# Attention and expert stage on eight cores: longer warming, an earlier copy of turned queries, values before queries, later weight pieces

## The chip, the cores and the metric

The kernel runs as one program on all 8 NeuronCores of one Trainium2 chip (cores 0 to 3 are one die, 4 to 7 the other). No core talks to another. The metric is the device time in microseconds of the slowest core. The engines are called TensorE (PE in the profile), ScalarE (ACT), VectorE (DVE), GpSimd (POOL) and SyncE (SP).

## The reference

For x of shape (4, 256, 512), with layernorms without weights:

```
a = attention(layernorm(x))          # 32 heads of 128, causal, 8 key/value heads behind a latent of 256 + 256
x = x + layernorm(a @ Wo.T)
y = shared_expert(h) + sum of the top 2 of 16 experts(h),  h = layernorm(x)   # silu(gate) * up, then down
x = x + layernorm(y)
```

All is float32. Keys and values come from a down projection to latents and an up projection; each key/value head serves four query heads.

## The kernel before, in words

Each core has one batch half: 128 query tokens (`OWN`) and all 256 tokens of its batch as keys. Every core reads all weights, some 36 MB, in the order of `STREAM` through six raw slots; SyncE issues the DMAs. float32 precision is had from faster fp32r matmuls: a weight *piece* (128x1024, or 128x512 for the first ones) is copied by ScalarE to a rounded high part (`cut_hi`, the helper `cut` on ScalarE, L843) and VectorE subtracts it from the raw piece to give the low part (`cut_lo`, L600). Activations are split the same way. A product is then three matmuls, hi*hi, lo*hi and hi*lo (helpers `three` and `three_each`, lines L314 to L325). Pieces are cut in one fixed order on both engines, counted in `n_cut`.

Start: TensorE runs `keep_warm(WARM_START)` on an identity matrix while x lands and is normalised, transposes the normalised x (`turn_x`, L350), runs `keep_warm(WARM_FIRST)`, and then `latents()` (L314 to L316), which needs the first cut pieces of w_lat. Each of the warming matmuls is plain float32 128x128 and shows as two instructions (L342). Then follow the queries of group 0, keys, scores of group 0, queries of group 1, values.

Attention goes over 8 groups of 4 heads (`for i in range(NG)`). In round i TensorE transposes the probabilities of group i (`turn_probs`), in rounds 0 and 1 makes two more groups of keys (`late_keys`, L397), projects half of an earlier group through w_o (`project`, into psW), makes the scores of group i+1 (L434, L435, from `q_turned`), applies the probabilities to the values (`attend`, L465 to L470; the last two matmuls need `pT_lo`), makes the queries of group i+2 (into psQ), in rounds 0 and 1 one more quarter of the values (`values`, L422, into psW), projects the rest, and transposes the new queries (`turn_queries`, L377, into psX).

ScalarE's order in a round, written out by hand: copy of the transposed probabilities `pT_high`, `late_k_out` in rounds 0 and 1, two pieces, four exponentials of group i+1, `o_high`, `q_out` (psQ to q_sb), in rounds 0 and 1 `v_high`, the other two pieces, and `q_turn_out` (psX to q_turned), on which the next scores wait. VectorE's: `pT_low`, row maxima of group i+1, two pieces, normalising of the probabilities, `o_low`, `v_low`, the other two pieces. How many pieces a round cuts is `pieces_to(TO_CUT[i]) - n_cut`: four each in all eight rounds, 44 in all. The project of group 0 is the first user of psW after the values and waits for `v_lo_done` 4.

After the last `project` (L321 to L325 into psW) come a layernorm (L604 to L736), transposes of x1 (L531), and the expert stage, a loop over `PAIRS` = 10 pairs of experts: gate and up product of pair u+1, transpose of the hidden values of pair u (`turn_hidden`, L560), down product of pair u-1. Ahead of the loop ScalarE cuts one piece and two more, VectorE one. In pair u VectorE computes `hidden(u)` (L780, L788), cuts half of the pieces then due by `FFN_TO_CUT[u]` (rounded up), computes `hidden_low(u)`, and cuts the rest; with pair 0 and pair 1 it has the router's selection as well (`choose`, `combine`, L759 to L770).

Of the kernel before, what the change touches and what calls it, by code (L numbers as in the profile page):

```python
# [30 lines left out]
NG, HPG, D = 8, 4, 128  # L31
# [59 lines left out]
def pieces_to(what):  # L91

    return sum(c <= AT[what] for c, _ in PIECES)
# [3 lines left out]

TO_CUT = [("o", i) for i in range(NG - 3)] + [("o", NG - 2), ("gu", 0), ("gu", 2)]
FFN_TO_CUT = [("gu", 3)] + [("dn", u) for u in range(1, PAIRS - 2)] + [("dn", PAIRS - 1)] * 2
WARM_START, WARM_FIRST, WARM_MIDDLE = 9, 8, 11  # L100


def build_program(nc, x, mask_in, w_q, w_lat, w_k, w_v, w_o, w_gate, w_gu, w_dn, out):
    dram = {"q": w_q, "o": w_o, "gu": w_gu, "dn": w_dn, "lat": w_lat, "k": w_k, "v": w_v}

    with ExitStack() as top:
# [205 lines left out]
        def _(pe):  # L312
# [21 lines left out]
            def whole(what, cols):  # L334

                pe.wait_ge(whole_landed[what], 16)
                return w_whole[what][:, cols]
# [17 lines left out]
            def queries(g, chs=range(CH)):  # L355
                if g:

                    pe.wait_ge(q_sb_done, g)
                if g in (2, 3):

                    pe.wait_ge(k_done, 2 * g + 2)

                pe.wait_ge(xT_hi_done, 1)
                for c in chs:
                    term = (xT_hi[:, c, 0:OWN], xT_lo[:, c, 0:OWN],
                            weights(AT["q", g], slice(c * QUARTER, (c + 1) * QUARTER)))
                    mm = three_each(psQ[:], [term], (xT_lo_done, 1), c == 0, c == CH - 1)
                    if c == CH - 1:
                        mm.then_inc(q_mm, 1)
# [38 lines left out]
            def late_keys(g):  # L408

                pe.wait_ge(q_sb_done, g // 2)  # L410
                for j in range(2):
                    keys(g + j, psQ[:, j * S:(j + 1) * S])

            def values(n):

                t, half = n % 2, n // 2
                if n >= 2:

                    pe.wait_ge(v_lo_done, n)
                for c in range(UPC):  # L420
                    at = c * NG * D + half * QUARTER
                    mm = nc.tensor.matmul(bank_v[n], lat[:, 1, c, t * P:(t + 1) * P],  # L422
                                          whole("v", slice(at, at + QUARTER)), start=c == 0, stop=c == UPC - 1)
                mm.then_inc(v_mm, 1)

            def scores(g):

                pe.wait_ge(q_done, g + 1)
                pe.wait_ge(k_done, g + 1)
                if g:  # L430
                    pe.wait_ge(score_max, 4 * g)
                for pair in range(2):
                    heads = slice(2 * pair, 2 * pair + 2)
                    nc.tensor.matmul(psS[:, pair, EARLY], q_turned[:, 0, heads, :], k_t[:, g, 0:P], start=True, stop=True)  # L434
                    nc.tensor.matmul(psS[:, pair, LATE], q_turned[:, 1, heads, :], k_t[:, g, :], start=True,  # L435
                                     stop=True).then_inc(score_mm, 1)

            def turn_probs(g):


                pe.wait_ge(prob_done, 4 * g + 4)
                if g:
                    pe.wait_ge(pT_lo_done, g)
                else:
                    pe.wait_ge(k_done, 4)
                for pair in range(2):
                    to = pair * P
                    nc.tensor.transpose(psT[:, 0, to:to + P], probs[:, pair, 0:P], ident[:])
                    nc.tensor.transpose(psT[:, 0, 2 * P + to:3 * P + to], probs[:, pair, P:2 * P], ident[:])
                    mm = nc.tensor.transpose(psT[:, 1, to:to + P], probs[:, pair, 2 * P:3 * P], ident[:])  # L450
                mm.then_inc(pT_mm, 1)

            def attend(g):
                pe.wait_ge(pT_hi_done, g + 1)
                if g:

                    pe.wait_ge(o_lo_done, g)

                if g % 4 == 0:
                    pe.wait_ge(v_lo_done, 2 * (g // 4) + 2)  # L460
                at = slice(g * D, (g + 1) * D)

                tiles = ((psO[:], slice(0, 4 * P)), (psO[:, 2 * P:4 * P], slice(4 * P, 6 * P)))
                for t, (dst, cols) in enumerate(tiles):
                    nc.tensor.matmul(dst, v_hi[:, t, at], pT_hi[:, cols], start=t == 0, stop=False)  # L465
                    nc.tensor.matmul(dst, v_lo[:, t, at], pT_hi[:, cols], start=False, stop=False)

                pe.wait_ge(pT_lo_done, g + 1)
                for t, (dst, cols) in enumerate(tiles):
                    mm = nc.tensor.matmul(dst, v_hi[:, t, at], pT_lo[:, cols], start=False, stop=t == 1)  # L470
                mm.then_inc(o_mm, 1)

            def project(g, heads):

                pe.wait_ge(o_hi_done, g + 1)
                if g == 0:

                    pe.wait_ge(v_lo_done, 4)
                mm = three_each(psW[:], [(o_hi[g % 3][:, h, :], o_lo[g % 3][:, h, :],
                                          weights(AT["o", g], slice(h * QUARTER, (h + 1) * QUARTER))) for h in heads],  # L480
                                (o_lo_done, g + 1), g == 0 and 0 in heads, g == NG - 1 and HPG - 1 in heads)
                if HPG - 1 in heads:
                    mm.then_inc(w_mm, 1)
# [19 lines left out]
            for i in range(NG):  # L503
                before, behind = PROJECTED[i]
                turn_probs(i)
                if i < 2:
                    late_keys(2 * i + 4)
                for g in before:
                    project(g, (0, 1))
                if i + 1 < NG:  # L510
                    scores(i + 1)
                attend(i)
                if i + 2 < NG:
                    queries(i + 2)
                if i < 2:
                    values(i + 2)
                for g in behind:
                    project(g, (2, 3) if g in before else range(HPG))
                if i + 2 < NG:
                    turn_queries(i + 2)  # L520
            project(NG - 1, range(HPG))

# [69 lines left out]
        def _(dve):  # L592
            n_cut, n_stat = [0], [0]
# [111 lines left out]


            for i in range(NG):
                todo = pieces_to(TO_CUT[i]) - n_cut[0]
                pT_low(i)
                if i + 1 < NG:  # L710
                    row_max(i + 1)
                cut(min(2, todo))
                if i + 1 < NG:
                    normalise_probs(i + 1)
                o_low(i)
                if i < 2:
                    v_low(i + 2)
                cut(todo - min(2, todo))
# [79 lines left out]
            for u in range(PAIRS):  # L798
                todo = pieces_to(FFN_TO_CUT[u]) - n_cut[0]
# [9 lines left out]
                if u == N_SHARED_PAIRS - 1:  # L809
# [7 lines left out]
                    todo = ahead  # L817
# [21 lines left out]
        def _(act):  # L839
            n_cut = [0]  # L840
# [39 lines left out]
            def v_high(n):  # L880
                high(v_mm, n + 1, v_hi[:, n % 2, n // 2 * QUARTER:(n // 2 + 1) * QUARTER], bank_v[n], v_hi_done)
# [7 lines left out]
            def q_turn_out(g):  # L889
                act.wait_ge(qT_mm, g + 1)  # L890
                if g:

                    act.wait_ge(score_mm, 2 * g)
                copy(q_turned[:], psX[:].rearrange("p (h e q) -> p e h q", h=HPG, e=2)).then_inc(q_done, 1)
# [8 lines left out]
            def pT_high(g):  # L903
                high(pT_mm, g + 1, pT_hi[:], psT[:].rearrange("p a b -> p (a b)")[:, 0:6 * P], pT_hi_done)

            def o_high(g):
                if g >= 3:

                    act.wait_ge(w_mm, g - 2)
                high(o_mm, g + 1, o_hi[g % 3][:].rearrange("p h (e q) -> p h e q", e=2),  # L910
                     psO[:].rearrange("p (e h q) -> p h e q", e=2, h=HPG), o_hi_done)
# [25 lines left out]


            for i in range(NG):
                todo = pieces_to(TO_CUT[i]) - n_cut[0]  # L940
                pT_high(i)
                if i < 2:
                    late_k_out(2 * i + 4)
                cut(min(2, todo))
                if i + 1 < NG:
                    exponentials(i + 1)
                o_high(i)
                if i + 2 < NG:
                    q_out(i + 2)
                if i < 2:  # L950
                    v_high(i + 2)
                cut(todo - min(2, todo))
                if i + 2 < NG:
                    q_turn_out(i + 2)
            cut(1)

# [21 lines left out]
            for u in range(PAIRS):  # L978
                todo = pieces_to(FFN_TO_CUT[u]) - n_cut[0]
# [86 lines left out]
```

## Time and profile before

| | us |
|---|---|
| median of 3 runs | 180.25 |
| lowest and highest of them | 163.03, 180.42 |
| the profiled execution's own time | 163.28 |
| its span, core 7, the slowest | 161.5 |
| spans of the cores | 158.8 to 161.5 |
| TensorE busy on core 7 | 151.3 (94%) |
| VectorE busy | 135.2 (84%) |
| ScalarE busy | 114.6 (71%) |

The time of an execution is that of the slowest core and holds 1.8 us around its span. Busy shares are sums over the whole span: which engine sets the pace changes with the stage. In timeline rows the columns are start (us from the start of the span), duration (us), engine, line, operation, output and inputs with their shapes, how many instructions were merged, and in brackets the idle time ahead with what ended it. A piece's busy time is a little longer than the distance from its start to the next start.

### The profile page before, as it was taken

Reading aid. Unit: us, or ns where it says so; the run is one execution under the profiler, and the core shown is the slowest. Engines: PE = TensorE matmul, PEld = TensorE weight load, DVE = VectorE, ACT = ScalarE, POOL = GpSimd, SP = SyncE. Lnnn points to the kernel's source line nnn. Section 1 sums busy time; section 2 is a strip of 40 time slices with the busy share of each in tenths; the row PEclk is TensorE's granted clock in tenths of the full one; section 3 lists DMA queues with packets and bytes.
Section 4 is the critical chain, followed back from the end, with each engine's and each line's share of the span. In section 5 each row is a group of like instructions: output and inputs, shape, how many; then the busy total and the mean of one; then the engine's idle time right before and its main releaser. Section 6 shows DMA issues by size and latency. Waiting matters only on the chain.

```text
span 161.5 us, 2462 instructions; the slowest of 8 cores (158.8 to 161.5 us)
## 1 busy us (share of the span) xinstructions
PE 151.3 (94%) x816; PEld 126.2 (78%) x816; DVE 135.2 (84%) x321; ACT 114.6 (71%) x212; POOL 3.6 (2%) x12
## 2 busy tenths in 40 slices
PE   6849999999999999999999999999999999999980
PEld 6739978588677588888888888796877888888870
DVE  2846816599699799989989899999599999999944
ACT  3344747789699789889797988983555887777600
POOL 1200000000000000000000000011000000000001
PEclk9995999999999999999999999999999999999996
DMA  6799999999957856666767364576409489994001
GB/s 142 152 377 350 311 342 332 339 347 333 343 211 260 256 185 193 235 246 217 254 235 260 130 237 158 203 203 248 130 0 308 114 346 277 282 307 190 0 4 65
DMA packets 6636, 36.83 MB, mean 228 GB/s; under 512 B 864, under 2 KB 1248, under 8 KB 3040
## 3 DMA queue, kind: packets, MB, share of 16 engines
q1 hardware_dynamic: 6480, 36.54, 67.8%
q8 instruction: 7, 0.11, 0.3%
q10 hardware_dynamic: 144, 0.13, 0.2%
q14 instruction: 5, 0.04, 0.1%
HBM read 36.41 MB, written 0.26 MB: 227 GB/s over the span
## 4 chain that ended last, share of the span: by engine, by line
PE 71%; DVE 15%; DMA 5%; ACT 4%; issue 3%; SPq 0%; DVEq 0%; ACTq 0%
DVE cut_lo L600 9%; PE psQ L322 6%; PE psQ L325 6%; PE psQ L321 6%; PE psS L321 5%; DMA raw<-w_lat 5%; PE psS L325 5%; PE psS L322 5%; PE psS L435 4%; PE psW L422 3%; ACT cut_hi L843 3%; PE psS L434 2%; PE psW L321 2%; PE psT L397 2%; PE psW L322 2%
## 5 line engine op out<-in xcount | busy, mean ns | idle before, releaser
L600 DVE TENSOR_TENSOR cut_lo<-raw,cut_hi 128x1024 fp32r<-128x1024 f32 (+1 forms) x68 | 76.2, 1155 | 10.8 <-ACT cut_hi L843 10.7
L843 ACT ACTIVATE cut_hi<-raw 128x1024 fp32r<-128x1024 f32 (+1 forms) x68 | 65.2, 1005 | 4.5 <-DMA raw<-w_lat 2.2
L900 ACT ACTIVATE probs<-probs,nmax 128x128 f32<-128x128 f32 (+1 forms) x32 | 14.2, 445 | 4.8 <-DVE nmax L663 4.7
L321 PE MATMUL psS<-cut_hi,xT_hi 128*128 128x512 f32 x40 | 16.1, 402 | 0.1
L322 PE MATMUL psS<-cut_lo,xT_hi 128*128 128x512 f32 x40 | 15.8, 395 | 0.0
L325 PE MATMUL psS<-cut_hi,xT_lo 128*128 128x512 f32 x40 | 15.5, 396 | 0.0
L321 PE MATMUL psW<-cut_hi,o_hi 128*128 128x512 f32 x32 | 13.1, 411 | 0.4 <-issue 0.4
L321 PE MATMUL psQ<-cut_hi,xT_hi 128*128 128x512 f32 x32 | 12.8, 400 | 0.0
L322 PE MATMUL psQ<-cut_lo,xT_hi 128*128 128x512 f32 x32 | 12.6, 394 | 0.0
L322 PE MATMUL psW<-cut_lo,o_hi 128*128 128x512 f32 x32 | 12.6, 394 | 0.0
L325 PE MATMUL psQ<-cut_hi,xT_lo 128*128 128x512 f32 x32 | 12.6, 393 | 0.0
L843 ACT ACTIVATE hid_hi<-psT 128x256 fp32r<-128x256 f32 x10 | 3.9, 385 | 11.0 <-PE psT L560 11.0
L342 PE MATMUL psX<-ident 128*128 128x128 f32 x56 | 8.6, 321 | 1.6 <-POOL ident L299 1.6
L325 PE MATMUL psW<-cut_hi,o_lo 128*128 128x512 f32 x32 | 9.7, 393 | 0.0
L659 DVE CUSTOM_DVE_ANT_0 probs<-psS,mask 128x128 f32<-128x128 f32 (+1 forms) x32 | 9.6, 353 | 0.0
L342 PEld LDWEIGHTS psX<-ident 128*128 128x128 f32 x56 | 8.3, 235 | 1.6 <-POOL ident L299 1.6
L435 PE MATMUL psS<-k_t,q_turned 128*128 128x256 f32 x32 | 9.6, 380 | 0.0
L325 PEld LDWEIGHTS psS<-cut_hi,xT_lo 128*128 128x128 f32 x40 | 7.4, 188 | 1.9 <-DVE xT_lo L625 0.2
L321 PEld LDWEIGHTS psS<-cut_hi,xT_hi 128*128 128x128 f32 x40 | 7.5, 188 | 1.6 <-ACT xT_hi L843 0.3
L322 PEld LDWEIGHTS psS<-cut_lo,xT_hi 128*128 128x128 f32 x40 | 7.5, 188 | 1.4
L671 DVE TENSOR_SCALAR probs<-probs,rinv 128x128 f32<-128x128 f32 (+1 forms) x32 | 8.1, 315 | 0.3
L625 DVE TENSOR_TENSOR pT_lo<-psT,pT_hi 128x768 fp32r<-128x768 f32 x8 | 7.6, 950 | 0.0
(159 smaller groups left out, 312.8 us busy)
## 6 DMA issues: line engine op xcount, KB each, us to landing
raw<-w_gu SPq DMA_DIRECT2D x10, 1024.0 KB, 5.3
raw<-w_q SPq DMA_DIRECT2D x8, 1024.0 KB, 15.6
raw<-w_o SPq DMA_DIRECT2D x8, 1024.0 KB, 5.2
raw<-w_dn SPq DMA_DIRECT2D x10, 512.0 KB, 5.5
raw<-w_lat SPq DMA_DIRECT2D x2, 512.0 KB, 8.9
w_k_raw<-w_k SPq DMA_DIRECT2D x1, 1024.0 KB, 13.5
w_v_raw<-w_v SPq DMA_DIRECT2D x1, 1024.0 KB, 17.6
x_own<-x SPq DMA_DIRECT2D x1, 256.0 KB, 2.6
```

Source lines behind the costliest of these rows:

```text
L321: nc.tensor.matmul(dst, hi_l, hi_r, start=start and n == 0, stop=False)
L322: nc.tensor.matmul(dst, hi_l, lo_r, start=False, stop=False)
L325: mm = nc.tensor.matmul(dst, lo_l, hi_r, start=False, stop=stop and n == len(pairs) - 1)
L342: nc.tensor.matmul(psX[:, 0:P], ident[:], ident[:], start=True, stop=True)
L422: mm = nc.tensor.matmul(bank_v[n], lat[:, 1, c, t * P:(t + 1) * P], whole("v", slice(at, at + QUARTER)), start=c == 0, stop=c == UPC - 1)
L435: nc.tensor.matmul(psS[:, pair, LATE], q_turned[:, 1, heads, :], k_t[:, g, :], start=True, stop=True).then_inc(score_mm, 1)
L600: nc.vector.tensor_tensor(cut_piece(cut_lo, c, q), raw_piece(c, q), fp(cut_piece(cut_hi, c, q)), ALU.subtract).then_inc(cut_done, 1)
L625: nc.vector.tensor_tensor(dst, src, fp(hi), ALU.subtract).then_inc(done, by)
L659: nc.vector.tensor_tensor_reduce(out=probs[:, pair, cols], in0=psS[:, pair, cols], in1=mask[:, cols], scale=float(D) ** -0.5, scalar=-3e38 ...
L671: nc.vector.tensor_scalar(p, p, rinv[:, i:i + 1], None, ALU.mult).then_inc(prob_done, 1)
L843: return nc.scalar.activation(dst, src, ACT.Copy)
L900: nc.scalar.activation(p, p, ACT.Exp, bias=nmax[:, i:i + 1], accum_out=rsum[:, i:i + 1]).then_inc(exp_done, 1)
```

## The change

The constants of the warming go from 9 and 8 to 11 and 13 matmuls; the third is as before. In round 0 the copy of the turned queries of group 2 goes ahead of the two pieces on ScalarE. In round 1 TensorE makes the values before the queries of group 3 (and ScalarE copies them in that order), and the turning of these queries goes to round 2, behind `turn_probs` on TensorE and behind `pT_high` on ScalarE. Rounds 6 and 7 cut to one piece less than before, on both engines: round 6 cuts three, round 7 four, so the piece that was last in round 7 and each after it comes one place later. Nothing else changes; the same matmuls, copies and DMAs are issued.

```diff
--- before.py
+++ after.py
@@ -97,7 +97,7 @@
 
 TO_CUT = [("o", i) for i in range(NG - 3)] + [("o", NG - 2), ("gu", 0), ("gu", 2)]
 FFN_TO_CUT = [("gu", 3)] + [("dn", u) for u in range(1, PAIRS - 2)] + [("dn", PAIRS - 1)] * 2
-WARM_START, WARM_FIRST, WARM_MIDDLE = 9, 8, 11
+WARM_START, WARM_FIRST, WARM_MIDDLE = 11, 13, 11
 
 
 def build_program(nc, x, mask_in, w_q, w_lat, w_k, w_v, w_o, w_gate, w_gu, w_dn, out):
@@ -503,6 +503,8 @@
             for i in range(NG):
                 before, behind = PROJECTED[i]
                 turn_probs(i)
+                if i == 2:
+                    turn_queries(3)
                 if i < 2:
                     late_keys(2 * i + 4)
                 for g in before:
@@ -510,13 +512,15 @@
                 if i + 1 < NG:
                     scores(i + 1)
                 attend(i)
+                if i == 1:
+                    values(3)
                 if i + 2 < NG:
                     queries(i + 2)
-                if i < 2:
-                    values(i + 2)
+                if i == 0:
+                    values(2)
                 for g in behind:
                     project(g, (2, 3) if g in before else range(HPG))
-                if i + 2 < NG:
+                if i + 2 < NG and i != 1:
                     turn_queries(i + 2)
             project(NG - 1, range(HPG))
 
@@ -705,7 +709,7 @@
 
 
             for i in range(NG):
-                todo = pieces_to(TO_CUT[i]) - n_cut[0]
+                todo = pieces_to(TO_CUT[i]) - n_cut[0] - (i >= NG - 2)
                 pT_low(i)
                 if i + 1 < NG:
                     row_max(i + 1)
@@ -937,20 +941,25 @@
 
 
             for i in range(NG):
-                todo = pieces_to(TO_CUT[i]) - n_cut[0]
+                todo = pieces_to(TO_CUT[i]) - n_cut[0] - (i >= NG - 2)
                 pT_high(i)
+                if i == 2:
+                    q_turn_out(3)
                 if i < 2:
                     late_k_out(2 * i + 4)
                 cut(min(2, todo))
                 if i + 1 < NG:
                     exponentials(i + 1)
                 o_high(i)
+                if i == 1:
+                    v_high(3)
                 if i + 2 < NG:
                     q_out(i + 2)
-                if i < 2:
-                    v_high(i + 2)
+                if i == 0:
+                    v_high(2)
+                    q_turn_out(2)
                 cut(todo - min(2, todo))
-                if i + 2 < NG:
+                if i >= 2 and i + 2 < NG:
                     q_turn_out(i + 2)
             cut(1)
 
```

## Rows read from the trace of the kernel before

**Rows 1.** Page, chain that ended last, by engine

```profile
PE 71%; DVE 15%; DMA 5%; ACT 4%; issue 3%; SPq 0%; DVEq 0%; ACTq 0%
```

**Rows 2.** Spans and mean granted clock of three cores

```profile
core 0: 158.8 us, clock 0.991
...
core 2: 159.8 us, clock 0.994
...
core 7: 161.5 us, clock 0.981
```

**Rows 3.** Timeline of TensorE, first latent matmul on core 0, core 2 and core 7

```profile
10.48 0.36 PE L314 MATMUL psS<-xT_hi,cut_hi 128*128 128x256 f32 x1 [0.74 <-DVE cut_lo L600]
...
11.34 0.37 PE L314 MATMUL psS<-xT_hi,cut_hi 128*128 128x256 f32 x1
...
11.60 0.36 PE L314 MATMUL psS<-xT_hi,cut_hi 128*128 128x256 f32 x1 [2.29 <-DVE cut_lo L600]
```

**Rows 4.** Timeline of TensorE, warming: start (core 7), second stretch (core 0, core 2)

```profile
1.56 4.02 PE L342 MATMUL psX<-ident 128*128 128x128 f32 x18 [1.56 <-POOL ident L299]
...
7.79 1.95 PE L342 MATMUL psX<-ident 128*128 128x128 f32 x16
...
8.34 3.24 PE L342 MATMUL psX<-ident 128*128 128x128 f32 x16
```

**Rows 5.** Windows, core 7: stretch, its length, PE busy (count), PEclk, DMA share, GB/s

```profile
13.00:14.00 1.00, 1.00 (x7) 0.50 1.05 385
...
16.00:17.00 1.00, 1.00 (x11) 1.00 1.05 299
```

**Rows 6.** Timeline of TensorE, core 7, around scores of group 2

```profile
46.12 0.49 PE L434 MATMUL psS<-k_t,q_turned 128*128 128x128 f32 x2 [0.24 <-ACT q_turned L843]
...
48.25 0.52 PE L470 MATMUL psO<-pT_lo,v_hi 128*128 128x512 f32 x2
```

**Rows 7.** Timeline of ScalarE, core 7, rounds 0 to 2

```profile
43.59 2.00 ACT L843 ACTIVATE cut_hi<-raw 128x1024 fp32r<-128x1024 f32 x2
45.49 0.59 ACT L843 ACTIVATE q_turned<-psX 128x512 f32<-128x512 f32 x1
...
55.70 0.59 ACT L843 ACTIVATE q_turned<-psX 128x512 f32<-128x512 f32 x1
56.17 0.81 ACT L843 ACTIVATE pT_hi<-psT 128x768 fp32r<-128x768 f32 x1
56.86 2.02 ACT L843 ACTIVATE cut_hi<-raw 128x1024 fp32r<-128x1024 f32 x2
```

**Rows 8.** Timeline of VectorE, core 7, round 0 to 1

```profile
44.67 2.36 DVE L600 TENSOR_TENSOR cut_lo<-raw,cut_hi 128x1024 fp32r<-128x1024 f32 x2 [0.26 <-ACT cut_hi L843]
46.95 0.95 DVE L625 TENSOR_TENSOR pT_lo<-psT,pT_hi 128x768 fp32r<-128x768 f32 x1
```

**Rows 9.** Timeline of TensorE, core 7, round 2

```profile
54.73 0.47 PE L321 MATMUL psW<-cut_hi,o_hi 128*128 128x512 f32 x1 [0.37 <-issue]
...
56.34 0.49 PE L434 MATMUL psS<-k_t,q_turned 128*128 128x128 f32 x2
```

**Rows 10.** Timeline of TensorE, core 7, last round and second hidden transpose

```profile
102.23 0.62 PE L470 MATMUL psO<-pT_lo,v_hi 128*128 128x512 f32 x2 [0.27 <-DVE pT_lo L625]
...
120.30 0.44 PE L560 MATMUL psT<-ident,hid 128*128 128x128 f32 x2
```

**Rows 11.** Timeline of VectorE, core 7, from the last group to pair 2

```profile
107.22 0.69 DVE L604 BATCH_NORM_STATS2 bn<-psW 128x6 f32<-128x512 f32 x1
...
115.82 0.48 DVE L780 SCALAR_TENSOR_TENSOR hid<-silu,rstd,psS 128x256 f32<-128x256 f32 x1 [1.15 <-ACT silu L962]
116.22 1.22 DVE L600 TENSOR_TENSOR cut_lo<-raw,cut_hi 128x1024 fp32r<-128x1024 f32 x1
...
119.77 0.47 DVE L780 SCALAR_TENSOR_TENSOR hid<-silu,rstd,psS 128x256 f32<-128x256 f32 x1
...
124.24 0.60 DVE L788 SCALAR_TENSOR_TENSOR hid<-silu,comb,psS 128x128 f32<-128x128 f32 x2
```

## The prediction

> **What bounds the kernel now.** I read the chain that ended last, the cores with their clocks, each engine's timeline stage by stage on core 7, the start on all cores, and the windows where the clock was low. The chain is TensorE for 71% and VectorE for 15% [rows 1]: the reader is to see that the change can pay only where TensorE waits or runs slowly, and in the stretch from round 6 to the second expert pair, where VectorE leads. The page is of core 7, 161.5 us, while core 0 has 158.8 [rows 2]. The start explains that. The first latent matmul begins at 10.48 on core 0, 11.34 on core 2 and 11.60 on core 7 [rows 3]. From there to the end of the span are 148.3, 148.5 and 149.9 us. So the end follows the start of the latents one for one, and core 7 has 1.5 us more. Those stand in its windows: from 13 to 14 us it ran 7 matmuls of this shape at a granted clock of 0.50, from 16 to 17 us 11 at 1.00 [rows 5]. These are the levels of 1.2 and 2.4 GHz. Ahead of the fall TensorE had been idle for 2.29 us [rows 3]; on core 0, which waited 0.74 us, no such fall is seen.
>
> **Sum for the warming.** Start: 18 instructions took 4.02 us from 1.56 [rows 4], 0.22 each, so two more matmuls, four instructions, add 0.9 us and end near 6.5 instead of 5.6. On the cores the first transpose began between 5.9 and 6.6 (when x was normalised), so it comes 0 to 0.6 us later. Behind it the splitting of x moves as much, but ScalarE there waits for w_lat (to 10.09 on core 7), which hides it; without that cover it would cost up to 0.6.
> Second stretch: 16 instructions took 1.95 us on core 0 and 3.24 on core 2 [rows 4], where TensorE was still at the low pace; 0.12 and 0.20 each. Five more matmuls are ten instructions: 1.2 or 2.0 us. At the high pace it begins near 8.0 and ends near 11.1 on every core. A core whose weights came early, as core 0, starts its latents at 11.1 instead of 10.48: 0.6 later, but it had 2.7 us in hand against core 7. Core 7 is bound by its weights, 11.60, with an idle time of 0.5 instead of 2.29 us ahead; I take it that its clock does not fall. That is -1.5 on the slowest core. Both ends: 0 if the clock falls as before, -2.0 if the slowest core is one that starts at 11.1 at full clock.
> Core 2 is the case against. It had no idle time ahead of its latents: the warming itself, at the low pace, held them to 11.34. By the same row ten more instructions, at the high pace that it had by then reached, move it to 12.5; if it stayed low to the end of the warming, to 13.4.
> The Trainium skill, page "TensorE: Matmul & The Clock Gate", section on the HAM clock gate, says that the throttled state is the default and activity releases it. By it the unbroken first stretch should bring every core up, and core 2's case would go; the trace agrees in that cores 0 and 7 were up in the second stretch, but core 2 after the same 18 instructions was not.
>
> **Sum for the turned queries of group 2.** Scores of group 2 waited 0.24 us for q_turned [rows 6], which ScalarE copied at 45.49 behind two pieces that took from 43.59 to 45.49 [rows 7]. Ahead of them the copy is done near 44.1, and scores start at 45.7, when the late keys are through: -0.4. ScalarE has the same work; but both pieces come one copy, 0.47 us, later. VectorE waited for just these (0.26 idle), and its transposed low probabilities start when they end, at 46.95 [rows 8]. They now start at 47.4 and end at 48.4, and the last matmuls of `attend`, which began at 48.25 [rows 6], begin at 48.4. So the 0.4 is lost again there, with 0.2 on top: +0.2, between -0.4 (if VectorE made the time up) and +0.5.
>
> **Sum for values ahead of queries.** Both orders take TensorE to about the same time, 53.1 before and 53.3 with the 0.2. Before, project of group 0 waited 0.37 us (for `v_lo_done`) and began at 54.73 [rows 9]; the values are now copied long before, so that wait goes, and project can begin near 54.5. But the next wait is worse. Scores of group 3 began at 56.34, just behind the project [rows 9], with q_turned copied from 55.70 to 56.29 [rows 7]. ScalarE's chain was: values copied when TensorE was through, two pieces, q_turned. Now it is: q_sb copied when TensorE is through, two pieces, pT_hi, q_turned. One copy more stands ahead of it: pT_hi, 0.69 us from 56.17 to the next start at 56.86 [rows 7]. So q_turned is ready at 56.29 + 0.69 + 0.2 = 57.2, the project is over at 56.1, and TensorE waits 1 us. Scores, `attend` and the queries of group 4 come 0.9 later, the 0.2 above included. From there to round 7 the timeline shows no idle TensorE, so nothing gives it back. Ends: -0.4 (the project's wait gone and no new one) and +1.0 (all of the pT_hi and the q_turned copies in front, less the wait saved). I take +0.9 for both reorderings together.
>
> **Sum for the later pieces.** Round 6 cuts one piece less, so VectorE reaches pT_lo of group 7 earlier; TensorE's wait of 0.27 for it goes [rows 10]. VectorE's last piece before the layernorm ended at 107.22, where the statistics began [rows 11], while TensorE's last project was through at 107.0. Both gains together let the statistics start near 106.8: -0.4. All up to `hidden(0)`, at 115.82 behind 1.15 us of waiting for silu [rows 11], moves with it; that wait holds no piece, since the one ahead of the router is still one. Then VectorE has two pieces where it had one, before `choose` and `hidden_low`: 1.13 us more (the piece of 1.22 less overlap). It is not idle between 116.22 and `hidden(1)` at 119.77, for which TensorE's transpose waited until 120.30 [rows 10, 11], nor up to `hidden(2)` at 124.24. So pair 1's transpose comes at 120.30 - 0.4 + 1.1 = 121.0. From pair 2 on TensorE sets the pace and keeps the 0.7. ScalarE takes the piece in a wait of 1.9 us for the transpose, at no cost. The slots of SyncE's DMAs come free one piece later around 105; its next transfer is needed many us later: 0. Ends: -0.4 (the piece found idle time) and +1.1 (no gain ahead): I take +0.7, since both rows show VectorE without idle time.
>
> Sum: -1.5 + 0.9 + 0.7 = +0.1 on the slowest core, span 161.6. The profiled execution took 163.28 for 161.5, so the forecast is **163.4 us**. The median of the three runs, 180.25, lies 17 us above the lowest, 163.03; my sum holds for an execution like the profiled one and the lowest, and says nothing on what made the other two longer.
>
> **Rivals.**
> A core comes up late through the longer warming. Place: second stretch on a core like core 2, of which there were three (2, 3, 5) with no idle time ahead of the latents. It decides when latents there start after 11.6. For it: they were at the low pace up to the latents. Against: the idle time ahead of their transposes, 0.6 to 0.8 us, is now filled. Start 12.5, span 12.5 + 148.4 + 0.9 + 0.7 = 162.5, time 164.3; at worst 13.4 and 165.2. This is the slower side.
> The reorderings are free. ScalarE's q_turned is not late, or VectorE makes the time up: +0.9 becomes -0.2, time 162.3. For it: ScalarE has some 0.5 us idle in each round. Against: that idle lies ahead of q_out, behind which the chain begins.
> The later piece pays. It lands in idle time of VectorE, -0.4 instead of +0.7: 162.3. Against: the rows show none.
> The clock falls all the same, after 0.5 us of idle: the change does not do what its warming is for, and 164.9 follows. Against: core 0, 0.74 us idle and no fall.
>
> **How the numbers follow.** Forecast 0.45 (its own range 162.8 to 164.0), late core 0.2, free reorderings 0.12, paying piece 0.1, clock falls 0.08, both gains together (161.2) 0.05. The range 161.9 to 165.0 leaves out the last, part of the worst start, and what I have not seen. About 2%, 3.3 us, is what a measurement of this kernel can tell from no change: faster asks for less than 160.0, slower for more than 166.5. No case reaches either; I give 0.03 and 0.03 for their combinations.
>
> **What would show it.** In the profile after: latents at 11.0 to 11.2 on most cores and no clock of 0.50 behind them; scores of group 2 without a wait, and idle time ahead of the last matmuls of `attend`; 0.9 to 1.1 us of idle TensorE ahead of the scores of group 3, with pT_hi between the pieces and q_turned on ScalarE; no wait ahead of the project of group 0; statistics 0.4 earlier against the last project; 1.1 us idle ahead of the transpose of pair 1. From the latents to the end 150.0 us on a core at full clock, against 148.4. The prediction is wrong if this distance stays at 148.4 or less, or if a core starts its latents after 12.

## The result, and the profile after

The kernel after takes 1.0075 times the time of the kernel before (95% interval 1.004 to 1.0109), some 1.2 us on 163: slower, and by less than 2%. The forecast was 163.4 us, 0.1 us slower, in a range of 161.9 to 165.0; the median of 22 executions is 167.12, against 164.44 before. Both medians hold executions in which some cores ran for a while at a lower granted clock, and the ratio leaves these out; in the profiled one (167.09 us) four cores did so from about 125 us on, so the rows below are of core 0, which did not.

The cores after, with their spans and mean clocks:

```profile
core 0: 161.5 us, clock 0.991
...
core 7: 161.6 us, clock 0.991
```

These answer to 158.8 and 161.5 in [rows 2]: what was the fastest core before has lost 2.7 us, and what was the slowest has lost nothing. The start on core 0, on TensorE's timeline: both stretches of warming, and the first latent matmul.

```profile
1.56 4.32 PE L342 MATMUL psX<-ident 128*128 128x128 f32 x22 [1.56 <-POOL ident L299]
...
8.15 3.07 PE L342 MATMUL psX<-ident 128*128 128x128 f32 x26
11.02 0.36 PE L314 MATMUL psS<-xT_hi,cut_hi 128*128 128x256 f32 x1
```

The second stretch takes 3.07 us at the high pace, and the latents follow it without idle time, at 11.02 against 10.48 [rows 3, 4]. On all eight cores they start between 10.47 and 11.29, and every second stretch takes 3.07 us. The first stretch takes 4.31 to 5.06 us, where it took 4.02 to 4.21 before: on six of the eight cores it grew by less than the 0.9 us of the forecast, and on six the transposes behind it still waited 0.39 to 0.94 us (0.81 on core 0). From the latents to the end core 0 takes 161.5 - 11.0 = 150.5 us; before it took 148.3, and 150.0 was forecast. (On core 1, whose latents start first, at 10.47, it is 151.2.)

Now TensorE of core 0 in rounds 1 and 2:

```profile
43.61 0.38 PE L434 MATMUL psS<-k_t,q_turned 128*128 128x128 f32 x2
...
46.33 0.62 PE L470 MATMUL psO<-pT_lo,v_hi 128*128 128x512 f32 x2 [0.56 <-DVE pT_lo L629]
...
52.64 0.48 PE L321 MATMUL psW<-cut_hi,o_hi 128*128 128x512 f32 x1
...
55.30 0.49 PE L434 MATMUL psS<-k_t,q_turned 128*128 128x128 f32 x2 [1.02 <-ACT q_turned L847]
```

The waits ahead of the scores of group 2 [rows 6] and of the project of group 0 [rows 9] are gone. In their place stand 0.56 us ahead of the last matmuls of `attend` and 1.02 us ahead of the scores of group 3. What they wait for is on ScalarE and VectorE of the same core:

```profile
41.49 0.59 ACT L847 ACTIVATE q_turned<-psX 128x512 f32<-128x512 f32 x1
41.96 2.00 ACT L847 ACTIVATE cut_hi<-raw 128x1024 fp32r<-128x1024 f32 x2
...
51.57 0.60 ACT L847 ACTIVATE q_sb<-psQ 128x512 f32<-128x512 f32 x1 [1.10 <-PE psQ L325]
52.06 2.00 ACT L847 ACTIVATE cut_hi<-raw 128x1024 fp32r<-128x1024 f32 x2
53.96 0.80 ACT L847 ACTIVATE pT_hi<-psT 128x768 fp32r<-128x768 f32 x1
54.65 0.60 ACT L847 ACTIVATE q_turned<-psX 128x512 f32<-128x512 f32 x1
```

```profile
43.05 2.36 DVE L604 TENSOR_TENSOR cut_lo<-raw,cut_hi 128x1024 fp32r<-128x1024 f32 x2 [0.74 <-ACT cut_hi L847]
45.33 0.95 DVE L629 TENSOR_TENSOR pT_lo<-psT,pT_hi 128x768 fp32r<-128x768 f32 x1
```

VectorE's wait for the first piece is 0.74 us instead of 0.26 [rows 8]: the 0.47 us copy that now stands ahead of it. In round 2 pT_hi stands between the pieces and q_turned, as [rows 7] show them the other way round. The later part, on VectorE and then TensorE of core 0:

```profile
105.86 0.69 DVE L608 BATCH_NORM_STATS2 bn<-psW 128x6 f32<-128x512 f32 x1
...
114.46 0.48 DVE L784 SCALAR_TENSOR_TENSOR hid<-silu,rstd,psS 128x256 f32<-128x256 f32 x1 [1.15 <-ACT silu L971]
114.86 2.35 DVE L604 TENSOR_TENSOR cut_lo<-raw,cut_hi 128x1024 fp32r<-128x1024 f32 x2
...
119.55 0.47 DVE L784 SCALAR_TENSOR_TENSOR hid<-silu,rstd,psS 128x256 f32<-128x256 f32 x1
```

```profile
100.83 0.56 PE L470 MATMUL psO<-pT_lo,v_hi 128*128 128x512 f32 x2
...
120.08 0.44 PE L564 MATMUL psT<-ident,hid 128*128 128x128 f32 x2 [1.09 <-DVE hid L784]
```

From the statistics to `hidden(0)` it is 8.60 us as before [rows 11], from `hidden(0)` to `hidden(1)` 5.09 instead of 3.95: one piece. TensorE's wait of 0.27 for pT_lo in the last round is gone, and 1.09 stands ahead of the transpose of pair 1, where [rows 10] show 120.30 without one.

### The profile page after: what moved, and what is told of

Same layout as the page of the kernel before. It is cut to its first block, busy times and chain, and to the rows that moved or that the text cites. A ratio compares the mean times of both kernels' runs of the same rounds, so it can differ in the third digit from the quotient of the medians.

```text
span 165.2 us, 2490 instructions; the slowest of 8 cores (161.5 to 165.2 us)
## 1 busy us (share of the span) xinstructions
PE 154.8 (94%) x830; PEld 130.0 (79%) x830; DVE 136.1 (82%) x321; ACT 114.0 (69%) x212; POOL 3.6 (2%) x12
## 4 chain that ended last, share of the span: by engine, by line
PE 74%; DVE 12%; DMA 5%; ACT 4%; issue 2%; SPq 0%; DVEq 0%; ACTq 0%
DVE cut_lo L604 7%; PE psQ L325 6%; PE psQ L322 6%; PE psQ L321 6%; DMA raw<-w_lat 5%; PE psS L321 5%; PE psS L325 5%; PE psS L322 5%; PE psS L435 4%; PE psW L422 3%; PE psW L321 3%; PE psW L325 3%; PE psW L322 3%; PE psT L397 2%; PE psS L434 2%
## 5 line engine op out<-in xcount | busy, mean ns | idle before, releaser
L321 PE MATMUL psS<-cut_hi,xT_hi 128*128 128x512 f32 x40 | 17.0, 424 | 0.1
L322 PE MATMUL psS<-cut_lo,xT_hi 128*128 128x512 f32 x40 | 16.7, 418 | 0.0
L325 PE MATMUL psS<-cut_hi,xT_lo 128*128 128x512 f32 x40 | 16.4, 418 | 0.0
L342 PE MATMUL psX<-ident 128*128 128x128 f32 x70 | 10.0, 308 | 1.6 <-POOL ident L299 1.6
L342 PEld LDWEIGHTS psX<-ident 128*128 128x128 f32 x70 | 9.7, 223 | 1.6 <-POOL ident L299 1.6
L325 PEld LDWEIGHTS psS<-cut_hi,xT_lo 128*128 128x128 f32 x40 | 8.2, 206 | 1.9 <-DVE xT_lo L629 0.2
L321 PEld LDWEIGHTS psS<-cut_hi,xT_hi 128*128 128x128 f32 x40 | 8.3, 207 | 1.7 <-ACT xT_hi L847 0.3
L322 PEld LDWEIGHTS psS<-cut_lo,xT_hi 128*128 128x128 f32 x40 | 8.2, 206 | 1.3
L847 ACT ACTIVATE q_sb<-psQ 128x512 f32<-128x512 f32 x8 | 4.8, 596 | 5.5 <-PE psQ L325 5.5
```

Source lines behind the costliest of these rows:

```text
L321: nc.tensor.matmul(dst, hi_l, hi_r, start=start and n == 0, stop=False)
L322: nc.tensor.matmul(dst, hi_l, lo_r, start=False, stop=False)
L325: mm = nc.tensor.matmul(dst, lo_l, hi_r, start=False, stop=stop and n == len(pairs) - 1)
L342: nc.tensor.matmul(psX[:, 0:P], ident[:], ident[:], start=True, stop=True)
L847: return nc.scalar.activation(dst, src, ACT.Copy)
```

## The experiments

All ratios are against the kernel before on the same chip. "Distance" is a core's span less the start of its first latent matmul; I take it from cores at full clock and leave out those whose latents start before 10.5, for a reason that the first experiment shows. In the kernel before it is 148.3 to 148.6 on the seven cores without a fall of the clock. A "fall" is a stretch at the lower clock level at the start. One like that of core 7 [rows 5] brings a core's mean clock to about 0.989. Where the profiled cores with a fall have 0.981 to 0.985, a low clock behind the last matmul is added, which costs nothing: core 0 of the kernel before has its 0.991 from there alone, with windows at 0.50 from 157 us on. So I count the executions with a core at a mean of 0.990 or less.

**The four parts alone.** Longer warming:

```diff
-WARM_START, WARM_FIRST, WARM_MIDDLE = 9, 8, 11
+WARM_START, WARM_FIRST, WARM_MIDDLE = 11, 13, 11
```

> Kernel before with 11 and 13 warming matmuls, nothing else. Theory 1 (reorderings and pieces cost, the warming does not): latents start at 11.0 to 11.3 on every core, from there to the end 148.4 us as before, no core with a clock of 0.50 behind the start; time 0 to 1.5 us below before, as the slowest core no longer has its late start. Theory 2 (the longer warming itself makes the kernel slower, since it puts a floor under the start of the latents): time 0.5 to 1 us above before.

Ratio 0.9982 (0.9958 to 1.0005): at best some 0.3 us faster, and no difference is within the interval. Theory 2 falls. The slowest core, averaged over the executions compared, has 160.0 us against 160.2. The latents start between 10.59 and 11.23, on six cores earlier than the 11.0 that was expected. The distance is 148.4 to 148.6 on five of the cores and 148.9 on two, but 149.4 on core 3:

```profile
core 0: 159.0 us, clock 0.992
...
core 3: 160.0 us, clock 0.992
```

Their first matmuls start at 10.64 and 10.59, so the start no longer tells them apart. ScalarE's pieces on core 0, and then on core 3, do:

```profile
12.90 1.15 ACT L843 ACTIVATE cut_hi<-raw 128x512 fp32r<-128x512 f32 x2 [1.28 <-DMA raw<-w_q]
...
14.29 1.15 ACT L843 ACTIVATE cut_hi<-raw 128x512 fp32r<-128x512 f32 x2 [2.29 <-DMA raw<-w_q]
```

The first pieces of w_q come 1.4 us later on core 3, and its span is 1.0 us longer; the first scores already come 1.1 us later there, counted from the latents (22.40 - 10.59 against 21.37 - 10.64). So the end follows the start of the latents only until the next weights are what is late. This is a second bound that the eight cores of the profile before did not show, and a reason why an earlier start pays less than one for one. No start time marks it sharply: core 2 starts at 10.60 and has 148.4.

The copy of the turned queries of group 2 ahead of the pieces:

```diff
                 if i < 2:
                     v_high(i + 2)
+                if i == 0:
+                    q_turn_out(2)
                 cut(todo - min(2, todo))
-                if i + 2 < NG:
+                if i + 2 < NG and i != 0:
                     q_turn_out(i + 2)
```

> Kernel before with only the copy of the turned queries of group 2 ahead of the two pieces on ScalarE. Theory 1 (the wait moves to the last matmuls of attend in round 1, and VectorE's cover is gone): the 0.24 us ahead of the scores of group 2 goes, 0.4 to 0.6 us appears ahead of the last attend matmuls, from the latents to the end 148.4 plus 0.2 to 0.4. Rival (VectorE makes it up later): 148.0 to 148.4.

Ratio 1.0012 (0.9984 to 1.0039), distance 148.7 to 149.3, some 0.3 to 0.5 us more. TensorE of core 1:

```profile
46.49 0.62 PE L470 MATMUL psO<-pT_lo,v_hi 128*128 128x512 f32 x2 [0.56 <-DVE pT_lo L625]
```

The wait is the same 0.56 as in the kernel after; the one ahead of the scores is gone. Theory 1 holds, the rival does not.

Values ahead of queries, with the turning in round 2 on both engines (the two hunks of the change in rounds 1 and 2, without the copy of group 2):

> Kernel before with only the values ahead of the queries of group 3 and the turning moved to round 2 on both engines. Theory 1 (one copy more stands ahead of q_turned): 0.7 us of idle time or more ahead of the scores of group 3, no wait ahead of the project of group 0, from the latents to the end 148.4 plus 0.7. Rival (with the other copy left where it was there is slack): plus 0.2 or less.

Ratio 1.0035 (0.9994 to 1.0076), which alone does not tell it from no change; distance 149.1 to 149.3: 0.8 more. TensorE of core 1:

```profile
51.98 0.48 PE L321 MATMUL psW<-cut_hi,o_hi 128*128 128x512 f32 x1
...
54.65 0.49 PE L434 MATMUL psS<-k_t,q_turned 128*128 128x128 f32 x2 [1.04 <-ACT q_turned L847]
```

The 1.04 us stand there without the other copy; theory 1 holds.

Pieces one place later:

```diff
-                todo = pieces_to(TO_CUT[i]) - n_cut[0]
+                todo = pieces_to(TO_CUT[i]) - n_cut[0] - (i >= NG - 2)
```

> Kernel before with only the pieces one place later from round 6 on. Theory 1 (a piece moves from a stretch where it cost 0.4 into one where it costs all of its 1.13): statistics 0.4 us earlier, 1.1 us idle ahead of the transpose of pair 1, from the latents to the end 148.4 plus 0.7 to 0.9. Rival (it finds idle time): 148.0.

Ratio 1.0041 (1.0014 to 1.0069), distance 149.0 to 149.3: 0.8 more, as theory 1 has it. TensorE of core 1:

```profile
118.65 0.44 PE L560 MATMUL psT<-ident,hid 128*128 128x128 f32 x2 [1.09 <-DVE hid L780]
```

The four ratios together are -0.18 + 0.12 + 0.35 + 0.41 = +0.70%, against +0.75% for the whole change. Each has an interval of 0.2 to 0.4 points to either side, so this alone proves little. The timelines tell more. These are the starts, counted from each core's first latent matmul, on cores whose scores of group 0 all come 10.73 to 10.74 us behind it:

| | last matmuls of `attend`, round 1 | scores of group 3 | statistics | `hidden(1)` |
|---|---|---|---|---|
| before, core 4 | 35.12 | 43.21 | 94.10 | 106.65 |
| e_turn2, core 4 | 35.31 | 43.51 | 94.41 | 106.97 |
| e_values, core 3 | 35.12 | 43.96 | 94.88 | 107.42 |
| e_pieces, core 3 | 35.13 | 43.21 | 93.73 | 107.41 |
| after, core 0 | 35.31 | 44.28 | 94.84 | 108.53 |

At `hidden(1)` the three parts alone are 0.32, 0.77 and 0.76 us late, 1.85 together, and the whole change is 1.88 late. The parts add.

**The change without its warming:** the kernel after with 9 and 8.

> Kernel after with the warming of before (9 and 8). Theory 1 (the parts add and the warming is worth 0.2 to 0.4 us on the slowest core): from the latents to the end 150.5 us as after, 1.0% slower than before, falls of the clock on some core in one of three to four executions. Rival (the warming is what makes the kernel after slower): 0.3% slower than before or less.

Ratio 1.0062 (1.0038 to 1.0087), distance 150.3 to 150.5. The rest of the change is what is slower; the rival falls. It sits below the 1.0% of theory 1, and below the 1.0075 with the warming: the intervals overlap, so no worth of the warming shows here. One of the six executions had a fall (a core at 162.4 us and 0.989).

**Where each cost sits.** If it is the pT_hi copy and the second piece ahead of q_turned that cost, putting q_turned between the pieces must free the scores of group 3:

```diff
-                cut(todo - min(2, todo))
+                if i == 1:
+                    cut(1)
+                    q_turn_out(3)
+                    cut(1)
+                else:
+                    cut(todo - min(2, todo))
```

> Kernel before with the values ahead of the queries of group 3 and the turning on TensorE in round 2, but ScalarE copies the turned queries between its two pieces, ahead of pT_high. Theory 1 (the loss came from the copy of pT_hi and the second piece standing ahead of q_turned): no wait ahead of the scores of group 3 and none ahead of the project of group 0; from the latents to the end 148.1 to 148.4 us against 149.2 with pT_high ahead. Rival (values ahead of queries cost by themselves, by the later q_sb): 148.8 or more.

There is no ratio with an interval, from too few executions; the distance is 148.5 to 148.8 on the cores at full clock, where 148.1 to 148.4 was expected. The scores wait no more. But TensorE of core 1 shows the wait at another place, and VectorE shows why:

```profile
56.67 0.62 PE L470 MATMUL psO<-pT_lo,v_hi 128*128 128x512 f32 x2 [0.46 <-DVE pT_lo L629]
```

```profile
53.09 1.23 DVE L604 TENSOR_TENSOR cut_lo<-raw,cut_hi 128x1024 fp32r<-128x1024 f32 x1 [1.12 <-ACT cut_hi L847]
54.52 1.23 DVE L604 TENSOR_TENSOR cut_lo<-raw,cut_hi 128x1024 fp32r<-128x1024 f32 x1 [0.21 <-ACT cut_hi L847]
55.66 0.95 DVE L629 TENSOR_TENSOR pT_lo<-psT,pT_hi 128x768 fp32r<-128x768 f32 x1
```

Each copy that ScalarE takes ahead of a piece comes out on VectorE as a later pT_lo. The cause of e_values is confirmed, since the loss shrinks from 0.8 to about 0.2 (`hidden(1)` at 106.84 on core 4, counted as in the table), but my figure missed: even the better order wins nothing against the kernel before.

If the later piece cost because it stood where VectorE is never idle, it must be free in the 1.15 us ahead of `hidden(0)`:

```diff
             route()
+            cut(1)
```

(in VectorE's program, on top of the edit of e_pieces)

> Kernel before with the later pieces of rounds 6 and 7, and one of the two pieces that VectorE then has behind hidden(0) put into its 1.15 us of waiting for silu ahead of it. Theory 1 (the later pieces cost because the added one stood where VectorE is never idle): the gain of 0.4 at the statistics stays, transpose of pair 1 without a wait, from the latents to the end 147.8 to 148.1 against 149.2 with the piece behind. Rival (the late pieces cost at another place, as in their DMAs or on ScalarE): 148.8 or more.

Distance 148.0 to 148.2 (148.4 on core 1, whose clock fell at the start), 1.1 us less than with the piece behind, and 0.3 less than before: theory 1, though at and just past the upper end of its 147.8 to 148.1. The ratio, 1.0011 (0.9965 to 1.0058) from two executions, says nothing. VectorE of core 3: the piece has taken the place of the wait for silu.

```profile
111.66 1.23 DVE L600 TENSOR_TENSOR cut_lo<-raw,cut_hi 128x1024 fp32r<-128x1024 f32 x1
112.81 0.47 DVE L780 SCALAR_TENSOR_TENSOR hid<-silu,rstd,psS 128x256 f32<-128x256 f32 x1
```

**Which stretch of warming does what.** Only the first longer (11, 8), and only the second (9, 13):

> Kernel before with 11 instead of 9 warming matmuls at the start and the second stretch as before (8). Theory 1 (the first stretch brings the clock up, the second keeps it up while the weights are awaited): few cores with late latents behind a slow second stretch, but falls to a clock of 0.50 as often as before, some core in one of four executions; time as before within 0.3%. Rival (the first stretch alone stops the falls): no core at a mean clock of 0.988 or less in any execution.

Ratio 1.0023 (0.9983 to 1.0062) from two executions, of which one had a core at 161.4 us and a mean clock of 0.984. So the rival, that the first stretch alone stops the falls, is out; how often they come could not be counted. In the profiled execution the second stretch took 1.95 us on all eight cores.

> Kernel before with 9 and 13 warming matmuls: only the second stretch longer. Theory 1 (it is the second stretch, filling the wait for the weights, that stops the falls): no core at a mean clock of 0.988 or less, but latents after 11.8 on cores whose second stretch runs at the low pace; time between 0.2% faster and 0.5% slower. Rival (the first stretch matters): falls as often as before.

Ratio 1.0043 (1.0018 to 1.0067): slower by itself, and the slowest core averaged 160.9 us. No core had a mean of 0.988 or less in twelve executions, as theory 1 says, but that limit was blind: in four of them a core stood at 0.989, with spans of 161.1 to 162.0 us, and the profiled one shows that this is a fall. So the clock fell in 4 of 12, as often as in the kernel before (16 of 47), and the rival holds. Core 7 of the profiled one, from the gap of 1.65 us ahead of the transposes, which the short first stretch left, to the first latent matmul:

```profile
7.01 0.76 PE L350 MATMUL psT<-ident,xn_own 128*128 128x128 f32 x4 [1.65 <-DVE xn_own L620]
...
8.67 4.48 PE L342 MATMUL psX<-ident 128*128 128x128 f32 x26
12.91 0.37 PE L314 MATMUL psS<-xT_hi,cut_hi 128*128 128x256 f32 x1
```

Windows of one us on this core (length; busy time and count of TensorE's matmuls, its weight loads, VectorE, ScalarE and GpSimd; then granted clock, DMA share, GB/s):

```profile
8.00:9.00 1.00, 1.00 (x6) 0.88 (x7) 0.70 (x2) 0.81 (x3) 0.00 (x0) 0.61 1.10 418
...
10.00:11.00 1.00, 1.00 (x6) 1.00 (x6) 0.60 (x1) 0.89 (x2) 0.00 (x0) 0.50 1.05 393
...
12.00:13.00 1.00, 1.00 (x12) 1.00 (x11) 0.96 (x2) 0.15 (x1) 0.00 (x0) 1.00 1.05 385
```

The clock had gone to the lower level, most of the second stretch ran at it, and the latents started at 12.91; the span is 161.3. This is the late core of my rivals. The same fall stands in two other profiles with 9 matmuls at the start, e_gap (core 1, behind 1.55 us of idle time) and e_between, whose core 7 has:

```profile
7.06 0.76 PE L350 MATMUL psT<-ident,xn_own 128*128 128x128 f32 x4 [1.40 <-DVE xn_own L624]
```

With 8 matmuls in the second stretch it was cheap: latents at 11.54 and 11.50, spans of 159.9 and 160.4. Over all profiled cores the second stretch ran at the low pace, wholly or mostly, on 13 of 64 with 9 matmuls at the start, and on none of 40 with 11. In the kernels with both stretches longer (after, e_warm, and e_best and e_warmgap below) the clock fell in none of 37 executions. So it is the longer first stretch that brings the second to the high pace on every core. That the longer second one is what stops the fall behind the wait for the weights, as on core 7 of the kernel before, rests on less: the one fall of e_start, which was not in the profiled execution, came without it.

**Versions meant to be faster.**

> All together: 11 and 13 warming matmuls, values ahead of queries of group 3 with the copy between the pieces, later pieces with one in VectorE's wait for silu; the copy of the turned queries of group 2 as before. Theory 1: the parts add, from the latents to the end 147.5 to 148.0, no falls of the clock, 0.4% to 0.8% faster than before. Rival (the gains hide each other or the start of the latents at 11.1 eats them): same as before.

Ratio 0.9977 (0.9941 to 1.0013), distance 148.3 on four cores and up to 148.8 on three, outside the 147.5 to 148.0 expected: the order with the copy between the pieces gives back most of what the gap wins, with the same wait of 0.46 for pT_lo as in e_between. So I left the reordering out:

> Kernel before with 11 and 13 warming matmuls and the later pieces with one of them in VectorE's wait for silu; no reordering of queries, values or their copies. Theory 1 (warming and gap each pay a little and add): from the latents to the end 148.0 to 148.2 us, no mean clock of 0.988 or less on any core, 0.3% to 0.6% faster than before. Rival (the latents' start at 11.1 takes the gain of the gap away): same as before within 0.1%.

Ratio 0.9973 (0.9951 to 0.9995), distance 147.9 to 148.1 on six cores and 148.4 on two. The slowest core averages 159.5 us against 160.2, no core falls. A quarter of a per cent is a little under the 0.3% to 0.6% expected; it is the only version whose interval lies wholly below 1, and only just.

## Why the prediction was wrong

**The step that failed: "Core 7 is bound by its weights, 11.60 [...] I take it that its clock does not fall. That is -1.5 on the slowest core."** The mechanism was right, the size was not. Longer warming, of both stretches, does stop the falls: in the executions compared, a core at a mean clock of 0.990 or less was there in 16 of 47 of the kernel before, and in none of 37 of the kernels with both stretches longer. But I took the slowest core of one profiled execution for the kernel. Two in three executions had no fall at all, and their slowest core averages 160.1 us; those with one average 160.5, and only one of the 16 reached the 161.5 of the profile. On the average of executions the term is 0.2 to 0.3 us (e_warm), with an interval that reaches nothing at all, not 1.5. The other side of it I had written down, 0.6 us later on a core like core 0, and set against the 2.7 us that this core had in hand in that one execution.

With -0.3 in place of -1.5 my own sum gives +1.3, and 1.2 was measured. That they agree so well is in part luck. The other terms came out at +1.9 on the timelines and not at the +1.6 of the sum, so that +1.6 was due; the interval of the ratio, 0.7 to 1.8 us, does not tell the two apart. Of the kernel before, nine executions in this comparison took 162.5 to 163.9 us and three 164.3 to 164.5; the cores of the three are not on record. Against the nine alone the kernel after is 1.6 us slower on average, against all twelve 1.3. The 1.8 us around the span was of that one execution too: over the executions compared it runs from 1.8 to 3.1, with a mean of 2.5 in the kernel before and 2.3 in the kernel after. What makes it vary no run shows.

**"The end follows the start of the latents one for one"** was right for the eight cores of the profile before, but for the fall on core 7, and for the late core of e_second (12.91, distance 148.4). It does not hold where the first pieces of w_q come late, as on core 3 of e_warm, which started at 10.59.

**The turned queries of group 2, +0.2:** the right way, the right place, and 0.2 at the last matmuls of `attend`. At the scores of group 3 it is 0.3: the restarted pair of matmuls takes 0.62 us where [rows 6] show 0.52, which is the other tenth.

**Values ahead of queries, +0.7 of the +0.9:** alone 0.8 (e_values), with 1.02 to 1.04 us of idle time where about 1 was forecast, for the reason given (e_between). Both reorderings together are 1.1 at the scores of group 3, not 0.9.

**The later pieces, +0.7:** alone 0.8 (e_pieces), with 1.09 where 1.1 was forecast, and the early statistics as said. The prediction held against the paying piece that "the rows show none", no idle time. They do: the 1.15 us ahead of `hidden(0)` stand in [rows 11], and in e_gap a piece put there turns the 0.8 lost into 0.3 won, by the distance.

**The first stretch:** 22 instructions were to take 4.9 us and took 4.3 to 5.1 in the kernel after, so the idle time ahead of the transposes was not filled, as the prediction had it, but stayed on six of eight cores. The cores came up all the same.

**The clock in the first stretch:** in e_second core 7 was at the lower level after 1.65 us of idle time, at 0.50 from 9 to 11 us, and at 1.00 from 12 us, with TensorE busy from 7.01 on. The Trainium skill's rule on the page "TensorE: Matmul & The Clock Gate", section on the HAM clock gate, that activity releases the throttled state, agrees with that.

**The rivals:** the late core appeared, in the profiled executions, in e_second alone. The free reorderings, the paying piece and a clock that falls all the same did not come in the kernel after. The range, 161.9 to 165.0, holds the executions that are compared, 164.09 to 165.08, but for the last by 0.08. It does not hold the median, 167.12, and the forecast of no change stands against a slowdown that is clear of noise.

## What to carry to other kernels

The slowest of eight cores in one profile is a draw, not the kernel. A limit on a mean, as 0.988 here, needs a look at what else is in the mean. Price an edit of the start on all cores, and weigh it by how often its case comes; one price that rests on one core's bad luck can hide three honest ones of the other sign. In a pipeline of three engines a copy moved ahead of a piece moves the piece, and whoever waits for it is read off the row of the next engine. Before moving work later, look for the idle time there: 1.15 us stood one instruction ahead of where the piece was put, and the same piece cost 0.8 us behind it and won 0.3 in it.

## What the runs showed of the hardware

Granted clock at the start: idle times of 1.40, 1.55 and 1.65 us ahead of the transposes were followed by the lower level (0.61 in the window from 8 to 9 us on core 7 of e_second), and one of 2.29 us ahead of the latents on core 7 of the kernel before [rows 3, 5]. Others of 1.76 us (e_gap, core 6) and 1.92 us (e_values, core 6) ahead of the latents were not, so the length of the idle time alone does not decide.

The granted clock of the profile does not show every slow stretch at the start. Core 2 of the kernel before took 3.24 us for the 16 instructions that took 1.95 elsewhere [rows 4], and its window reads 1.00:

```profile
9.00:10.00 1.00, 1.00 (x6) 1.00 1.02 422
```

On four cores of the kernel after the clock stood at a third level, 0.81 of full, from about 126 us to the end:

```profile
130.00:150.00 20.00, 20.00 (x106) 0.81 0.88 266
```

(core 2; core 0 in the same window has 120 matmuls at 1.00.) Those four cores have spans of 165.0 to 165.2 us, the other four 161.5 to 161.8. What brought it was not tried.
